# Filling the pipeline: the first batch's key transfers issued from ScalarE, its aggregation started on the plain adjacency

### What does this kernel compute?

```python
eig = jnp.linalg.eigvalsh(L)                 # L is the 512x512 adjacency here
lam_max = eig[-1] + 1e-08
L_norm = 2.0 * L / lam_max - jnp.eye(N)
xp = jnp.einsum('mn,bnf->bmf', L_norm, x)    # "aggregation", per batch
h = relu(layernorm(xp @ Wc + bc, g1, be1))
x1 = h + x
q, k, v = x1 @ Wq, x1 @ Wk, x1 @ Wv          # 4 heads of 32
scores = q k^T / sqrt(32), masked by the adjacency, softmax, times v ...
```

### What was edited?

For the first batch alone the 16 transfers of the keys are issued by ScalarE, eight behind its copy `k_high` and eight behind its copy `vT`, while SyncE issues only the 16 of the queries. All other batches keep the old way. The aggregation of the first batch no longer uses `adjD`: TensorE multiplies by the plain adjacency, two of the four tiles ahead of the dot products' matmul and two behind it, and then adds four 128-column matmuls with `lamI`, the identity times minus half the eigenvalue. VectorE makes `lamI` and `lam2` first and `adjD` after them, and the second batch's aggregation waits for `adjD`.

```diff
+        lamI = H[:, 1280:1280 + P]
+        def first_batch(x):
+            return x[0] is None and x[1] == 0
+        def stack_part(eng, p, dst, src, places):
+            for n in places:
+                r = slice(n * HD, (n + 1) * HD)
+                for h in range(HEADS):
+                    eng.dma_start(dst[p][r, h, :].bitcast(F32), src[h * HD:(h + 1) * HD, :].bitcast(F32)).then_inc(s[f"stacked{p}"], 16)
 # SyncE
                 sp.wait_ge(s["high_ready"], at(b, 2, 0))
-                part(Qs, q_high, 0)
-                part(Qs, q_high, 1)
-                sp.wait_ge(s["high_ready"], at(b, 2, 1))
-                part(Ks, k_high, 0)
-                part(Ks, k_high, 2)
+                stack_part(sp, p, Qs, q_high, (0, 1))
+                if not first_batch(b):
+                    sp.wait_ge(s["high_ready"], at(b, 2, 1))
+                    stack_part(sp, p, Ks, k_high, (0, 2))
                 sp.wait_ge(s["low_ready"], at(b, 2, 0))
-                part(Qs, q_low, 2)
-                part(Qs, q_low, 3)
-                sp.wait_ge(s["low_ready"], at(b, 2, 1))
-                part(Ks, k_low, 1)
-                part(Ks, k_low, 3)
+                stack_part(sp, p, Qs, q_low, (2, 3))
+                if not first_batch(b):
+                    sp.wait_ge(s["low_ready"], at(b, 2, 1))
+                    stack_part(sp, p, Ks, k_low, (1, 3))
-            with sp.Fori(0, PAIRS - 1) as i:
+            for p in range(2):
+                prepare((None, p), p)
+            with sp.Fori(1, PAIRS - 1) as i:
 # TensorE
             ins.then_inc(s["vec_done"], 1)
+            pe.wait_ge(s["x_loaded0"], 16)
+            for t in (0, 1):
+                mm(bank[FRONT][:, :], xT[0][:, t, :], adjT[:, t, :], start=t == 0, stop=False, skip_group_check=True)
             pe.wait_ge(s["dots_ready"], 1)
             mm(bank[3][:, 0:2], ones[0:1, :], small[0:1, 16:18], start=True, stop=True).then_inc(s["dots_spread"], 1)
+            for t in (2, 3):
+                mm(bank[FRONT][:, :], xT[0][:, t, :], adjT[:, t, :], start=False, stop=False, skip_group_check=True)
-            def x_agg(p, t):
+            def x_agg(x, p, t):
+                if first_batch(x):
+                    return mm(bank[FRONT][:, t * P:(t + 1) * P], xT[0][:, t, :], lamI, start=False, stop=t == NT - 1, skip_group_check=True)
 ...
                                 if seen >= 1:
                                     pe.wait_ge(s["v_ready"], at(batch(x, -1)))
+                                if seen == 1:
+                                    pe.wait_ge(s["lam_ready"], 2)
-                            ins = x_agg(p, t)
+                            ins = x_agg(x, p, t)
 # ScalarE
                         go(k_high[:], bank[FRONT][:, :], ACT.Copy).then_inc(s["high_ready"], 1)
+                        if first_batch(d[0]):
+                            act.wait_ge(s["high_ready"], at(d[0], 2, 1))
+                            stack_part(act, d[1], Ks, k_high, (0, 2))
 ...
                         go(vT[d[1]][:, :, :].rearrange("p t d -> p (t d)"), bank[FRONT][:, :], ACT.Copy).then_inc(s["v_ready"], 1)
+                        if first_batch(d[0]):
+                            act.wait_ge(s["low_ready"], at(d[0], 2, 1))
+                            stack_part(act, d[1], Ks, k_low, (1, 3))
 # VectorE
+            v.tensor_scalar(lamI, ident[:], small[:, 34:35], None, ALU.mult)
+            v.tensor_scalar(lam2[:], small[:, 33:34], 2.0, None, ALU.mult).then_inc(s["lam_ready"], 1)
             for t in range(NT):
-                v.scalar_tensor_tensor(out=adjD[:, t, :], ...)
-            v.tensor_scalar(lam2[:], small[:, 33:34], 2.0, None, ALU.mult).then_inc(s["lam_ready"], 1)
+                ins = v.scalar_tensor_tensor(out=adjD[:, t, :], ...)
+            ins.then_inc(s["lam_ready"], 1)
```

More of the change, by code:

```diff
@@ L371, in stack, with prepare @@
             def stack(b, p):
[L373 to L377, removed]
                 sp.wait_ge(s["high_ready"], at(b, 2, 0))
-                part(Qs, q_high, 0)
-                part(Qs, q_high, 1)
-                sp.wait_ge(s["high_ready"], at(b, 2, 1))
-                part(Ks, k_high, 0)
-                part(Ks, k_high, 2)
-                sp.wait_ge(s["low_ready"], at(b, 2, 0))
-                part(Qs, q_low, 2)
-                part(Qs, q_low, 3)
-                sp.wait_ge(s["low_ready"], at(b, 2, 1))
-                part(Ks, k_low, 1)
-                part(Ks, k_low, 3)
-            with sp.Fori(0, PAIRS - 1) as i:
+                stack_part(sp, p, Qs, q_high, (0, 1))
+                if not first_batch(b):
+                    sp.wait_ge(s["high_ready"], at(b, 2, 1))
+                    stack_part(sp, p, Ks, k_high, (0, 2))
+                sp.wait_ge(s["low_ready"], at(b, 2, 0))
+                stack_part(sp, p, Qs, q_low, (2, 3))
+                if not first_batch(b):
+                    sp.wait_ge(s["low_ready"], at(b, 2, 1))
+                    stack_part(sp, p, Ks, k_low, (1, 3))
+            def prepare(b, p):
+                sp.wait_ge(s["x1_ready"], at(b))
+                load_x(batch(b, 2), p)
+                stack(b, p)
+            for p in range(2):
+                prepare((None, p), p)
+            with sp.Fori(1, PAIRS - 1) as i:
                 for p in range(2):
[L394 to L397, removed]
+                    prepare((i, p), p)
             for p in range(2):
@@ L1046, in _ @@
             link(v.tensor_scalar(small[:, 34:35], small[:, 32:33], -0.5, None, ALU.mult))
+            v.tensor_scalar(lamI, ident[:], small[:, 34:35], None, ALU.mult)
+            v.tensor_scalar(lam2[:], small[:, 33:34], 2.0, None, ALU.mult).then_inc(s["lam_ready"], 1)
             for t in range(NT):
-                v.scalar_tensor_tensor(out=adjD[:, t, :], in0=ident[:], scalar=small[:, 34:35], in1=adjT[:, t, t * P:(t + 1) * P],
+                ins = v.scalar_tensor_tensor(out=adjD[:, t, :], in0=ident[:], scalar=small[:, 34:35], in1=adjT[:, t, t * P:(t + 1) * P],
                                        op0=ALU.mult, op1=ALU.add)
-            v.tensor_scalar(lam2[:], small[:, 33:34], 2.0, None, ALU.mult).then_inc(s["lam_ready"], 1)
+            ins.then_inc(s["lam_ready"], 1)
             v.sem_inc(s["hs_ready"], HS)
```

### Where does the old version spend its time?

How to read it: one execution, slowest core, us unless ns; L and a number is a source line. 1 busy time by engine, 2 the same in 40 slices (tenths; PEclk the granted TensorE clock), 3 DMA queues, 4 the chain that set the end, 5 groups by cost and what they waited for, 6 DMA issues and landing times.

```text
span 1502.7 us, 25237 instructions
## 1 busy us (share of the span) xinstructions
PE 1303.8 (87%) x7971; PEld 937.3 (62%) x7971; DVE 1004.8 (67%) x2986; ACT 806.4 (54%) x1554; POOL 329.4 (22%) x419
## 2 busy tenths in 40 slices
PE   7985688999999999999986689889987797969997
PEld 3743566666676766666664258776875575437774
DVE  4652476776776676777664278888988796136775
ACT  1321576777667777777774176567655342632221
POOL 0000122222221222222212022212221443013441
PEclk9996899999999999999998799999998899989999
DMA  8001222222221222221100000000000000000001
GB/s 235 3 1 51 76 64 64 63 54 55 55 52 51 60 56 63 63 63 48 46 21 1 5 1 1 1 0 0 0 0 0 1 0 0 0 0 21 28 28 36
DMA packets 47532, 51.28 MB, mean 34 GB/s; under 512 B 9017, under 2 KB 27504, under 8 KB 47472
## 3 DMA queue, kind: packets, MB, share of 16 engines
q1 hardware_dynamic: 47470, 50.53, 12.9%
HBM read 12.74 MB, written 4.19 MB: 11 GB/s over the span
## 4 chain that ended last, share of the span: by engine, by line
PE 65%; DVE 15%; ACT 9%; issue 5%; SPq 3%; POOL 1%; DMA 1%; DVEq 0%; ACTq 0%; POOLq 0%
PE bank L421 9%; PE bank L638 7%; PE bank L464 5%; PE bank L546 4%; PE bank L511 3%; PE bank L526 3%; PE bank L760 3%; SPq L377 3%; PE bank L749 2%; PE bank L754 2%; PE bank L661 2%; PE bank L615 2%; PE bank L663 2%; ACT arena L880 2%; PE bank L662 2%
## 5 line engine op out<-in xcount | busy, mean ns | idle before, releaser
L421 PEld LDWEIGHTS bank<-ident,arena 128*128 128x128 f32 x1616 | 198.5, 146 | 145.9 <-issue 82.6
L421 PE MATMUL bank<-ident,arena 128*128 128x128 f32 x1616 | 246.6, 284 | 48.3 <-DVE arena L1063 11.7
L1109 DVE CUSTOM_DVE_ANT_0 arena<-bank,maskb 128x512 f32<-128x512 f32 x256 | 171.3, 684 | 105.6 <-PE bank L526 105.6
L827 ACT ACTIVATE arena<-arena,negmax 128x512 f32<-128x512 f32 x256 | 184.0, 719 | 61.3 <-DVE negmax L1109 60.9
L1367 POOL TENSOR_SCALAR vpe<-mv 128x4 f32<-128x4 f32 x112 | 27.9, 249 | 680.3 <-DVE mv L1073 595.8
L526 PE MATMUL bank<-Ks,Qs 128*128 128x512 f32 x256 | 141.4, 554 | 26.2 <-ACT arena L832 13.1
L880 ACT ACTIVATE arena<-bank,lbias 128x512 f32<-128x512 f32 (+1 forms) x252 | 148.1, 634 | 21.5 <-PE bank L672 14.6
L638 PE MATMUL bank<-adjT,arena 128*128 128x512 f32 x256 | 132.3, 617 | 14.3 <-DVE arena L1186 14.3
L661 PE MATMUL bank<-rounded,Qs 128*128 128x512 f32 (+1 forms) x252 | 98.6, 391 | 32.6 <-DVE ag L1193 32.4
L1369 POOL TENSOR_TENSOR rstd<-vpe,halves 128x4 f32<-128x4 f32 x112 | 116.3, 1039 | 9.4
L1407 POOL CAST rounded<-H 128x512 fp32r (+1 forms) x72 | 65.6, 918 | 238.4 <-DVE H L1218 127.3
(11 more groups left out here) (249 smaller groups left out, 2813.2 us busy)
## 6 DMA issues: line engine op xcount, KB each, us to landing
Qs<-q_high SPq DMA_DIRECT2D x128, 64.0 KB, 2.0
Ks<-k_high SPq DMA_DIRECT2D x128, 64.0 KB, 2.0
Qs<-q_low SPq DMA_DIRECT2D x128, 64.0 KB, 2.0
Ks<-k_low SPq DMA_DIRECT2D x128, 64.0 KB, 2.0
arena<-in_x SPq DMA_DIRECT2D x16, 256.0 KB, 2.8
out<-arena SPq DMA_DIRECT2D x16, 256.0 KB, 2.3
arena<-in_adj SPq DMA_DIRECT2D x1, 1024.0 KB, 5.2
W<-in_L_gnn_W SPq DMA_DIRECT2D x2, 128.0 KB, 2.2
```

The source lines that it names most:

```text
L421: ins = tr(dst[:, t * P:(t + 1) * P], src(t), ident[:])
L827: go(prob[n % 4], prob[n % 4], ACT.Exp, bias=negmax[p][:, n:n + 1], scale=-1.0, accum_out=sums[p][:, n:n + 1]).then_inc(s["probs_ready"], 1)
L1109: v.tensor_tensor_reduce(out=prob[n % 4], in0=bank[n % 4][:, :], in1=maskb[:, tasks[n][0], :], scale=1.0, scalar=3.0e38, op0=ALU.add, op1= ...
```

### How long did it take before?

| | |
|---|---|
| time, median of 3 | 1506.89 us (1503.85 to 1507.11) |
| profiled execution: time | 1504.48 us |
| profiled execution: span | 1502.7 us |
| PE busy | 1303.8 us (87%) |
| DVE busy | 1004.8 us (67%) |
| ACT busy | 806.4 us (54%) |
| POOL busy | 329.4 us (22%) |
| chain that ended last | PE 65%, DVE 15%, ACT 9%, issue 5%, SPq 3% |

### What was predicted before the run?

The prediction took the pipeline's start as a chain with almost no overlap. Aggregation (2.4 us) and keys bring the first scores 8 us earlier; the second batch's chain passes on 6.3, giving 1500.6 us, range 1497.5 to 1504.3.

### What happened to the run time?

Faster: a run takes 0.54% less time than it did.

| | before | after |
|---|---|---|
| time, median | 1506.89 us (1503.85 to 1509.27, 5 runs) | 1496.19 us (1493.54 to 1502.52, 5 runs) |
| ratio, 95% interval | | 0.9946 (0.9927 to 0.9965) |
| profiled execution: time, span | 1504.48 us, 1502.7 us | 1502.52 us, 1500.8 us |

The kernel is faster by 0.54% (0.35 to 0.73%), which of 1506.89 us is 8.1 us (5.3 to 11.0). The two medians alone lie 10.7 us apart. The forecast gain, 6.3 us, lies within the interval too, so the measured times alone do not say that it was too small; the traces do. The profiled execution of after happened to be the slowest of its five, so its span says little about the gain; the stretch in which the change acts has to be read by itself.

The account below looks back on a forecast made before the run.

Parts of the forecast that it names:

- The forecast gain, 6.3 us: Second batch's shift starts 6.3 us earlier, at 150.7; its first scores and the kernel's end follow by the same amount.
- the predicted path: Start of the pipeline: eigenvalue, first batch's front part, 32 issues on one queue, scores; gains there reach the end.
- The aggregation, forecast at 2.4 us: First batch's aggregation: full tiles start at 110.0 instead of 114.37, ending near 118.0, 2.4 us earlier.
- VectorE's longer way to lam: First aggregation: VectorE's chain behind the later dot products' matmul hides under the second pair of tiles.
- The price of an issue on ScalarE: First batch's key transfers: eight issues take 4.95 us on ScalarE, the same price per issue as before.
- The danger named, 1.3 us per issue: Issues cost ScalarE 1.3 us instead of 0.62, second batch's shift 4 us later, kernel 1511 us; slower given 0.05.
- the second batch's chain: Second batch's shift, q, 32 issues and first scores set the rest, so the gain is 6.3 us, not 8.
- forecast 2.1: ScalarE's copy vT, behind eight key issues, slips by 2.1 us, and with it the second batch's aggregation and reciprocal deviation.
- the 3.9 that the forecast implies: Second batch's shift, counted without the aggregation's gain: 6.3 us earlier in all, less 2.4.
- forecast 8: First batch's first scores, waiting for the last key transfers, come at about 146.6, 8 us earlier than 154.84.

### Why the predicted path held and one of its prices did not

**Main cause.** The gain is the fill of the pipeline: from the last matrix product of the preparation to the second batch's first scores it took 83.07 us before and takes 73.42 with the change, 9.65 us less, and the measured time fell by 8.1 us (5.3 to 11.0). About 1 us of the 9.65 lies in a stretch that was longer in the trace of before than in all five others, and is not shown to be the change's. More than half comes from the aggregation: with its part alone the aggregation ended 5.4 us earlier and the kernel took 0.9953 of the time before (7.1 us less, 4.5 to 9.6). The keys' part alone gave 0.9984 (2.4 us less, 0.8 to 4.2), and 3.7 us in the trace.

**The aggregation, forecast at 2.4 us, brought 5.4: the mis-sized term.** The prediction started it (times of the trace before) at 110.0 instead of 114.37, which was right, and priced its full tiles at the 6.1 us that the kernel before had taken, the diagonal at 1.5 and the dot products' matmul at 0.4, 8.0 us in all. They took 5.0 us: 1.91, 0.31, 1.91 and 0.91. The 6.1 had been measured at a granted clock of 0.50 over most of the stretch (1.2 GHz), behind two pauses of TensorE of 1.55 and 2.46 us with 0.38 us of work between them; with the change there is no pause, and the clock reads 1.00 (2.4 GHz). When throwaway matmuls filled those pauses in the kernel before, the same aggregation took 3.77 us; with the keys' part alone, where the pauses stand, it took 6.03. So the clock alone was worth 2.3 us at the end of the aggregation. The rest, 3.1 us, is the start 4.4 us earlier, less 0.3 for the dot products' matmul that now stands between the tiles and 0.9 for the added diagonal. The Trainium skill, "TensorE: Matmul & The Clock Gate", section "What's actually happening", says that the array's clock is set by how busy it has been recently and that activity releases the throttle; the 6.10 and 3.77 us agree with that.

**That VectorE's longer way to lam would hide was right.** The dot products' matmul came later than before, but the chain has TensorE alone from the product with `adjT` to the end of the aggregation, 5.29, 1.91, 0.31, 1.91 and 0.91 us without a gap.

**The price of an issue on ScalarE was right.** Eight issues took 5.11 and 5.07 us there, against 4.95 us on SyncE before. The danger named, 1.3 us per issue, didn't come about. The Trainium skill, "DMA: Bandwidth & Descriptors", section "Issuing engines are not separate DMA queues", says that starting transfers from several engines at once saves only the time that a sequencer takes to start them, usually small beside the transfer, as all run on the same 16 DMA engines. One issue was small here too, 0.59 us against about 2.0 us to landing, but 32 of them in a row were the limit: before, they took 20.0 us from the start of the first (132.82 us) to the end of the last, whose transfer landed 2.0 us later. From the chain of waits of the kernel before:

```profile
152.81 1.98 DMA Ks<-k_low
```

**That the second batch's chain, not the first batch's scores, would set the rest was right, but two waits on that way were missing.** The prediction had the second batch's front part held back by vT, ScalarE's copy of the first batch's values, which now stands behind eight issues. Counted from the first batch's q_high, vT slipped by 2.3 us (forecast 2.1) and the second batch's reciprocal deviation by 2.1. The prediction let the second batch's shift, the step of the layer norm that uses that deviation, start as soon as the deviation was there. It started 0.7 us after it and came 3.3 us earlier than before, against the 3.9 that the forecast implies (6.3 less 2.4): it stood on VectorE behind two score tasks, which themselves had been held until the second batch's centring was done. From the shift to the second batch's scores the trace shows another 0.9 us less (29.8 against 30.7), which gives a net of 4.2 us; but with throwaway matmuls alone that stretch also took 29.3 us, so the 0.9 is not shown to come from the keys.

The prediction also let the first batch's scores wait for the transfers alone. In TensorE's list they stand behind the second batch's projection, and with the keys' part alone they began at 153.9 us, right behind that projection at 153.0, though the last transfer had been issued by 150.8. In the changed kernel they came 11.3 us earlier than before (forecast 8), 5.4 of it from the aggregation.

The test of this chain: with the eight k_high transfers given back to SyncE, so that vT was not delayed, the first batch's scores came 0.5 us later and the second batch's 1.3 us earlier. A kernel whose first scores set the end would have moved the other way. The 1.3 us is from one trace on each side and rests in part on their clocks; the sign does not, since the clock in the second batch's aggregation was the lower one where the scores came earlier (6.00 us against 5.11).

**The fill's gain reaches the end, as far as the traces show.** The profiled execution of the changed kernel took 1320.4 us from the second batch's scores to its end, before 1314.9, which by itself would say that 5.5 us are given back later. With the k_high transfers on SyncE and all else changed that distance was 1315.1 us, with the keys' part alone 1315.1, with the aggregation's part alone 1317.9. The code behind the fill is the same in all of them, and the profiled execution of the changed kernel took 6.3 us more than its median, so a loss that goes with the change is unlikely; only one trace of that kernel exists. Of the 5.5 us, 1.3 fall before the first aggregation of the next layer, where two stretches have a granted clock of 0.76 and 0.77 against 0.87 and 0.89 before; what made up the rest was not followed.

The forecast gain of 6.3 us was thus too small in the trace mainly by one price, a duration read at half clock and carried into a place where the clock would be full. That the range nevertheless holds the time by the ratio (1498.8 us) owes something to its width: its low end is a gain of 9.4 us.

### What carries over to other kernels?

A matmul's duration in a trace belongs to the clock it ran at: before it is used as the price of work that will stand behind a busy TensorE, look at the granted clock of its stretch. Work that needs only part of its input can be put in a pause ahead of the last input (here the plain adjacency, with the diagonal added by four 128-column matmuls in 0.91 us), and here it paid twice, 3.1 us by the time itself and 2.3 by the clock of the work. When issues are split over two queues, place them so that the issuing engine's own next copy, on which the next batch depends, isn't behind them: with only half the key transfers on ScalarE the fill was 1.3 us shorter than with all of them, in one trace of each.

### What did the runs show of the hardware?

Two pauses of 1.55 and 2.46 us, with 0.38 us of matmul between them, were followed by 4.2 us at a granted clock of 0.50; filled with throwaway matmuls they were followed by 1.00, and the 20 matmuls behind them went from 6.10 to 3.77 us. The same 20 matmuls of the second batch's aggregation took 5.1 to 6.2 us in the six traces, at mean granted clocks of 0.72 to 0.60. An issue of a 64 KB transfer between two places in SBUF kept either queue for 0.63 to 0.64 us, with one queue at work or with two at once (5.11 us for eight on ScalarE while SyncE took 5.05 and 5.09).
